# Middle attention with the position bias and the maximum's subtraction added in PSUM by TensorE, and the range of its output taken per tile

### Which function is being tuned?

```python
def fake_quant(x, bits=8):
    qmax = 2.0 ** bits - 1.0
    mn, mx = (jnp.min(x), jnp.max(x))          # over the whole tensor
    scale = (mx - mn) / qmax + 1e-12
    zp = jnp.round(-mn / scale)
    return (jnp.clip(jnp.round(x / scale) + zp, 0.0, qmax) - zp) * scale
...
        kr = jnp.repeat(k, H // G, axis=1)
        att = jnp.einsum('bhqd,bhkd->bhqk', q, kr) / jnp.sqrt(jnp.float32(hs))
        att = att + fire_bias(T, fire_w1, fire_b1, fire_w2, fire_b2, fire_c, fire_L)
        causal = jnp.tril(jnp.ones((T, T), bool))
        att = jnp.where(causal, att, -jnp.inf)
        att = jax.nn.softmax(att, axis=-1)
        att = fake_quant(att)
        vr = jnp.repeat(fake_quant(v), H // G, axis=1)
        y = jnp.einsum('bhqk,bhkd->bhqd', att, vr)
        y = fake_quant(y)
```

### What was edited?

The bias is divided by the score scale sS, bounded below by -1e30, and split into three bf16 parts (once, before stage B, on VectorE, in seven dependent steps of 1024 columns each). For every half tile TensorE adds the three parts into the bank through an identity matrix (128x512 bf16, six matmuls a tile) ahead of the score matmuls. VectorE takes the maximum straight from PSUM, in bf16; TensorE adds its negative into the bank (one 128x512 bf16 matmul a half); ScalarE's exponential reads PSUM with the scale sS. The multiplication by 1/sum moves from VectorE to GpSimd, the factor 255 to ScalarE; the copy of the values out of PSUM moves from ScalarE to VectorE; the three subtractions of MAGIC become one instruction. The range of the output is taken per tile in stage B (two 128x128 reductions), and over the 32 results afterwards. The order of the pieces and the planned beat of stage B are new.

```diff
-        ("quantise", 0, dict(act=17.492, dve=0.000)), ("shift0", 0, dict(dve=20.776, pool=53.541)),
...
+        ("quantise", 0, dict(act=0.000, dve=12.582)), ("own", 0, dict(pool=2.965)), ("centre", 0, dict(act=7.744)),
...
-BEAT = {PH_A: 17.500, PH_M0: 1.600, PH_Q: 3.000, PH_B: 8.300, PH_C: 14.000, PH_M1: 2.900}
+BEAT = {PH_A: 17.500, PH_M0: 1.600, PH_Q: 3.000, PH_B: 6.700, PH_C: 14.000, PH_M1: 2.900}
...
+        bias_bf = w["f0_w1"][:, 0:24 * T].bitcast(BF16).rearrange("p (i h k) -> p i h k", i=3, k=T)
...
-                if name in ("shift0", "shift1"):
+                if name in ("normalise0", "normalise1"):
...
-                    pool.wait_ge(S["shift"][t], at("shift", 0, f"max{n}"))
+                    pool.wait_ge(S["soft"][t], at("soft", 0, f"inv{n}"))
...
-                    nc.gpsimd.tensor_tensor(pv, pv, rmax[:, t, 8 * n:8 * n + 8].unsqueeze(2).broadcast_to([P, 8, T]),
-                                            ALU.subtract)\
+                    nc.gpsimd.tensor_tensor(pv, pv, rinv[:, t, 8 * n:8 * n + 8].unsqueeze(2).broadcast_to([P, 8, T]),
+                                            ALU.mult)\
...
+                    act.wait_ge(S["att_ps"][t], at("att_ps", use, "low" + n))
+                    nc.scalar.activation(P_(t)[:, mine], (lo if n == "0" else hi)(t)[:, 0:half], ACT.Exp,
+                                         scale=sS[:, :] if quantised else float(C // heads) ** -0.5)\
...
-                    nc.scalar.activation(P_(t)[:, mine], P_(t)[:, mine], ACT.Copy, bias=MAGIC)\
+                    nc.scalar.activation(P_(t)[:, mine], P_(t)[:, mine], ACT.Identity, scale=QMAX, bias=magic[:, :])\
...
-                    for i in range(3):
-                        nc.scalar.activation(qkvq[:, t, i], qkvq[:, t, i], ACT.Copy, bias=-MAGIC)\
-                            .then_inc(S["quant"][t], 1)
+                    nc.scalar.activation(qkvq[:, t], qkvq[:, t], ACT.Copy, bias=-MAGIC).then_inc(S["quant"][t], 1)
...
+                    if phase == PH_B:
+
+                        for n in range(2):
+                            for i in range(3):
+                                nc.tensor.matmul(bank[2 * t + n][:, :], ident_bf[:, :],
+                                                 bias_bf[:, i, 8 * n:8 * n + 8, :],
+                                                 start=i == 0, stop=False, skip_group_check=True)
...
+            pe.wait_ge(stat_dve, STAT_BIAS)
             run(pe, "pe", PH_B, stage_b)
...
-                    if phase == PH_B:
-                        nc.vector.scalar_tensor_tensor(mine, ps, sS[:, :], bias[:, 8 * n:8 * n + 8, :],
-                                                       ALU.mult, ALU.add).then_inc(S["soft"][t], 1)
-                        v.wait_ge(S["soft"][t], at("soft", 0, f"biased{n}"))
-                        nc.vector.tensor_reduce(most, mine, AX.X, ALU.max).then_inc(S["shift"][t], 1)
-                    else:
-                        nc.vector.tensor_reduce(rmax_bf[:, t, n * hh:(n + 1) * hh], ps, AX.X, ALU.max)\
-                            .then_inc(S["shift"][t], 1)
+                    nc.vector.tensor_reduce(rmax_bf[:, t, n * hh:(n + 1) * hh], ps, AX.X, ALU.max)\
+                        .then_inc(S["shift"][t], 1)
...
+            link(nc.vector.reciprocal(per_sS[:, :], sS[:, :]))
+            link(nc.vector.tensor_scalar(bias[:, :, :], bias[:, :, :], per_sS[:, :], NEG, ALU.mult, ALU.max))
+            for i in range(3):
+                link(nc.vector.tensor_copy(bias_bf[:, i], bias[:, :, :]))
+                if i < 2:
+                    link(nc.vector.tensor_tensor(bias[:, :, :], bias[:, :, :], bias_bf[:, i], ALU.subtract))
...
+                if name == "values":
+                    v.wait_ge(S["att_ps"][t], at("att_ps", 0, "proj"))
+                    for odd in range(2):
+                        half = slice(64 * odd, 64 * odd + 64)
+                        ins = nc.vector.tensor_copy(
+                            vblocks(t, 16)[half, :, :, 9 * odd:9 * odd + 8],
+                            hi(t)[half, 2 * P:3 * P].rearrange("p (b j d) -> p b j d", b=2, d=8))
+                    ins.then_inc(S["v"][t], 1)
...
-                    v.wait_ge(S["soft"][t], at("soft", 0, "inv" + n))
-                    nc.vector.scalar_tensor_tensor(pv, pv, QMAX, rinv[:, t, heads].unsqueeze(2)
-                                                   .broadcast_to([P, 8, T]), ALU.mult, ALU.mult)\
-                        .then_inc(S["soft"][t], 1)
...
+                if name == "range":
+                    tile = qkv[:, 0, bass.ds(r * (G * P) + t * P, P)]
+                    here = bass.ds(r * G + t, 1)
+                    v.wait_ge(S["o"][t], at("o", 0, "done"))
+                    nc.vector.tensor_reduce(rng[:, here, 0:1].rearrange("p a i -> p (a i)"), tile, AX.X, ALU.max)
+                    nc.vector.tensor_reduce(rng[:, here, 3:4].rearrange("p a i -> p (a i)"), tile, AX.X, ALU.min)\
+                        .then_inc(S["ranged"][t], 1)
...
-            ranges(qkv[:, 0, :], qkv[:, 0, :], 1, 6, 7)
+            ranges(rng[:, :, 0:1].rearrange("p n i -> p i n"), rng[:, :, 3:4].rearrange("p n i -> p i n"), 1, 6, 7)
```

More of the change, by code:

```diff
@@ L62 @@
     "att_ps": {PH_A: seq(3, "k", "proj", "side", "scores", "low0", "low1", "pT0", "pT1", "o"), PH_Q: seq(1, "proj"),
-               PH_B: seq(1, "proj", "side", "scores", "pT0", "pT1", "o"),
+               PH_B: seq(1, "proj", "side", "scores", "low0", "low1", "pT0", "pT1", "o"),
                PH_C: seq(1, "k", "proj", "side", "scores", "low0", "low1", "pT0", "pT1", "o")
@@ L88 @@
     "conv": {PH_C: seq(3)},
-    "quant": {PH_B: [(i, e) for e in "abc" for i in range(3)], PH_C: seq(1, "a", "b", "c")},
-    "soft": {PH_B: seq(1, "biased0", "biased1", "sum0", "inv0", "normed0", "sum1", "inv1", "normed1")},
+    "quant": {PH_B: [(i, e) for e in "ab" for i in range(3)] + [(0, "c")], PH_C: seq(1, "a", "b", "c")},
+    "soft": {PH_B: seq(1, "sum0", "inv0", "sum1", "inv1")},
     "rounded": {PH_B: seq(1, "0", "1")},
@@ L104 @@
     "stored": {PH_A: seq(1), PH_Q: seq(1)},
-    "ranged": {PH_Q: seq(1)},
+    "ranged": {PH_Q: seq(1), PH_B: seq(1)},
     "slot_in": {PH_M0: seq(1), PH_M1: seq(1)},
@@ L116 @@
 COUNTED = {PH_M0: 2, PH_M1: 26 + 2 + 2}
-STAT_Y = 15
+STAT_QKV = 12
+STAT_BIAS = STAT_QKV + 7
+STAT_Y = STAT_BIAS + 3
 W0, D0 = C, C + 1
@@ L194 @@
     PH_B: [
-        ("quantise", 0, dict(act=17.492, dve=0.000)), ("shift0", 0, dict(dve=20.776, pool=53.541)),
[L196 to L201, removed]
+        ("quantise", 0, dict(act=0.000, dve=12.582)), ("own", 0, dict(pool=2.965)), ("centre", 0, dict(act=7.744)),
+        ("values", 0, dict(pe=14.305, dve=20.804)), ("normalise0", 0, dict(dve=29.982, pool=19.874, act=27.485)),
+        ("scores", 0, dict(pe=20.619)), ("shift0", 0, dict(dve=26.413, pe=21.995)),
+        ("normalise1", 0, dict(dve=30.881, pool=22.728, act=29.113)), ("shift1", 0, dict(dve=27.299, pe=23.773)),
+        ("softmax0", 0, dict(act=24.908)), ("softmax1", 0, dict(act=26.203)),
+        ("turn0", 0, dict(pe=29.703, act=32.439)), ("turn1", 0, dict(pe=32.039, act=33.442)),
+        ("weigh", 0, dict(pe=34.492, dve=42.054)), ("range", 0, dict(dve=43.054))],
     PH_C: [
@@ L398, in decoder_kernel @@
         sS = sb("sS", [P, 1])
+        per_sS = sb("per_sS", [P, 1])
         bank = [ctx.enter_context(nc.psum_tensor(f"bank{i}", [P, 512], F32)) for i in range(2 * G)]
+        bias_bf = w["f0_w1"][:, 0:24 * T].bitcast(BF16).rearrange("p (i h k) -> p i h k", i=3, k=T)
         def lo(t):
@@ L474, in phase_over @@
                 engine.wait_ge(S[last][t], total(last, phase))
-                if phase == PH_Q:
-                    engine.wait_ge(S["ranged"][t], total("ranged", PH_Q))
+                if phase in (PH_Q, PH_B):
+                    engine.wait_ge(S["ranged"][t], total("ranged", phase))
         @block.sync
@@ L658, in own_b @@
             def own_b(at, t):
-                pool.wait_ge(S["quant"][t], at("quant", 1, "c"))
+                pool.wait_ge(S["quant"][t], at("quant", 0, "c"))
                 nc.gpsimd.tensor_tensor(*own_keys(t, 16, qkvq[:, t, 1]), ALU.mult).then_inc(S["kblk"][t], 1)
@@ L866, in attention_stage @@
                 if name in ("softmax0", "softmax1"):
-                    if quantised:
-                        act.wait_ge(S["pool_x"][t], at("pool_x", 0, n))
-                    else:
[L870 to L873, removed]
+                    act.wait_ge(S["att_ps"][t], at("att_ps", use, "low" + n))
+                    nc.scalar.activation(P_(t)[:, mine], (lo if n == "0" else hi)(t)[:, 0:half], ACT.Exp,
+                                         scale=sS[:, :] if quantised else float(C // heads) ** -0.5)\
                         .then_inc(S["probs"][t], 1)
                 if name in ("normalise0", "normalise1"):
-                    act.wait_ge(S["soft"][t], at("soft", 0, "normed" + n))
-                    nc.scalar.activation(P_(t)[:, mine], P_(t)[:, mine], ACT.Copy, bias=MAGIC)\
```

(25 more changed lines are left out.)

### What does the profiler show before the change?

How to read it: one execution, slowest core, us unless ns; L and a number is a source line. 1 busy time by engine, 2 the same in 40 slices (tenths; PEclk the granted TensorE clock), 3 DMA queues, 4 the chain that set the end, 5 groups by cost and what they waited for, 6 DMA issues and landing times.

```text
span 1802.8 us, 47732 instructions
## 1 busy us (share of the span) xinstructions
PE 1503.4 (83%) x16142; PEld 1087.7 (60%) x16142; DVE 1125.0 (62%) x3474; ACT 892.4 (49%) x2463; POOL 1028.8 (57%) x1979
## 2 busy tenths in 40 slices
PE   4998988989899975884648888849988989888598
PEld 2676666666666644663635556636665666565498
DVE  2456555556555635335879999846767766674586
ACT  3465655555465633661247777614544444443232
POOL 5455757657476645887844444314555545653476
PEclk9999999989899976997855555558989888896699
DMA  7000000000000002323300000000000000000221
GB/s 199 6 11 11 27 14 22 18 17 23 11 25 14 18 14 62 88 83 99 91 5 2 0 0 0 1 18 11 13 21 20 20 15 17 21 12 10 65 70 50
DMA packets 78878, 55.14 MB, mean 31 GB/s; under 512 B 17505, under 2 KB 74465, under 8 KB 78241
## 3 DMA queue, kind: packets, MB, share of 16 engines
q1 hardware_dynamic: 69696, 37.45, 7.8%
q0 software_dynamic: 7040, 15.56, 2.6%
q10 hardware_dynamic: 2016, 0.35, 0.1%
HBM read 31.45 MB, written 21.86 MB: 30 GB/s over the span
## 4 chain that ended last, share of the span: by engine, by line
PE 53%; POOL 17%; DVE 13%; issue 10%; ACT 3%; DMA 2%; SPq 1%; DVEq 0%; POOLq 0%; ACTq 0%
PE bank L1050 12%; PE bank L1073 9%; PE bank L1083 8%; PE bank L1152 4%; PE bank L999 4%; POOL rstd L640 3%; POOL scratch_out L725 3%; PE bank L1061 3%; POOL h L646 2%; PE bank L1092 2%; PE bank L1161 2%; PE bank L1022 2%; PE bank L992 2%; PE bank L1211 1%; POOL scratch_rows L701 1%
## 5 line engine op out<-in xcount | busy, mean ns | idle before, releaser
L1327 DVE TENSOR_REDUCE rmax_bf<-bank 128x8 bf16<-128x512 f32 (+1 forms) x320 | 196.1, 630 | 215.6 <-PE bank L1050 215.6
L1073 PE MATMUL bank<-ident,big 128*128 128x128 f32 x1408 | 262.5, 325 | 23.7 <-ACT big L871 21.2
L637 POOL TENSOR_TENSOR veps<-mv,eps 128x1 f32<-128x1 f32 (+1 forms) x256 | 49.1, 192 | 389.2 <-DVE mv L1295 378.7
L1083 PEld LDWEIGHTS bank<-vb,big 128*64 128x64 f32 x5632 | 214.5, 161 | 48.1 <-issue 28.7
L881 ACT ACTIVATE big<-bank 128x512 f32<-128x512 f32 (+1 forms) x384 | 209.6, 563 | 54.0 <-PE bank L1073 49.9
L1083 PE MATMUL bank<-vb,big 128*64 128x18 f32 (+1 forms) x5632 | 231.7, 230 | 4.3 <-ACT big L881 4.2
L1050 PE MATMUL bank<-kown,qk 32*64 32x256 f32 (+1 forms) x2560 | 216.6, 410 | 18.2 <-ACT vb L861 2.7
L871 ACT ACTIVATE big<-bank 128x512 f32<-128x512 f32 (+1 forms) x320 | 173.1, 554 | 109.3 <-PE bank L1061 108.4
L1073 PEld LDWEIGHTS bank<-ident,big 128*128 128x128 f32 x1408 | 197.1, 168 | 49.1 <-ACT big L871 32.7
L640 POOL TENSOR_TENSOR rstd<-veps,minus_half 128x1 f32<-128x1 f32 (+1 forms) x256 | 159.5, 623 | 20.1
L1050 PEld LDWEIGHTS bank<-kown,qk 32*64 32x64 f32 x2560 | 71.8, 141 | 150.4 <-PE bank L1050 86.7
(11 more groups left out here) (274 smaller groups left out, 3427.6 us busy)
## 6 DMA issues: line engine op xcount, KB each, us to landing
slot_rows<-scratch_rows SPq DMA_DIRECT2D x72, 65.0 KB
slot_rows<-scratch_rows SPq DMA_DIRECT2D x36, 128.5 KB
ctxin<-in_ctx SPq DMA_DIRECT2D x64, 64.0 KB, 2.0
scratch_mid<-xres SPq DMA_DIRECT2D x64, 64.0 KB, 1.6
xin<-scratch_mid SPq DMA_DIRECT2D x64, 64.0 KB, 1.7
big<-scratch_out SPq DMA_DIRECT2D x64, 64.0 KB, 1.9
w_f_w<-in_f_w SPq DMA_DIRECT2D x3, 1024.0 KB, 7.2
xin<-in_x SPq DMA_DIRECT2D x32, 64.0 KB, 2.8
```

The lines of the kernel that those rows point to most:

```text
L1073: last = nc.tensor.transpose(bank[2 * t + n][:, c * P:(c + 1) * P], P_(t)[:, j * P:(j + 1) * P], ident[:, :])
L1083: last = nc.tensor.matmul(lo(t)[64 * b:64 * b + 64, j * W:(j + 1) * W], PT(t)[:, j * P + 64 * b:j * P + 64 * b + 64], vb[:, b, j], start=T ...
L1327: nc.vector.tensor_reduce(rmax_bf[:, t, n * hh:(n + 1) * hh], ps, AX.X, ALU.max)\
```

### How fast was the old version?

| what | value |
|---|---|
| time, median of 3 | 1800.83 us (1795.67 to 1802.89) |
| the profiled execution: own time, span | 1804.59 us, 1802.8 us |
| busy shares of the span | PE 83%, VectorE 62%, GpSimd 57%, ScalarE 49% |
| first and last start of L1322 (one per half tile, 64 in all) | 932.2 us, 1162.5 us |
| whole-tensor range after stage B, L1596 and L1597 | 1175.10 to 1183.97 us, 4.42 us each |
| first transpose of stage C (L992 on the chain) | 1187.38 us |

### What happened to the run time?

New time over old: 0.974, so faster.

The changed kernel takes 1754.68 us (median of 4 runs, 1749.95 to 1756.19) against 1801.86 us (median of 4, 1795.67 to 1803.23): a ratio of 0.974, 95% interval 0.9711 to 0.977. The profiled execution took 1756.19 us with a span of 1754.4 us.

A forecast was written before the change was run, and what follows sets the result against it. The prediction took VectorE to pace stage B before and TensorE after, at about 6.3 us a tile. Its terms summed as 1801 - 35 - 8 + 6 = 1764 us, range 1738 to 1795.

The forecast's parts named there:

- Who paced the stage before: Stage B: VectorE sets the pace at 7.4 us a tile, busy 93%, against TensorE's 89% at clock 0.50.
- The clock would rise under the added matmuls: Stage B: a TensorE that never pauses should look like stage A, 94% busy at clock 0.97, instead of 0.50.
- My strongest way to the other side: Stage B: clock stays at 0.50, TensorE needs about 9.8 us a tile, kernel about 1876 us; slower by over 0.5%: 0.09.
- Who would pace the stage after: Stage B: TensorE paces at about 6.3 us a tile with small gaps, 32 x (7.4 - 6.3) = 35 us saved.
- its old work at the high clock: TensorE in stage B: existing work shrinks from 6.6 to about 4.1 us a tile, by the score matmuls' ratio 0.59.
- eight bf16 matmuls: TensorE in stage B: eight added 128x512 matmuls a tile, at 0.25 to 0.39 us each, add 2 to 2.6 us.
- less 3.0 and plus 1.1: VectorE in stage B: loses biased eviction and normalising product, gains value copies and reductions; 7.4 becomes about 5.4 us a tile.
- The range per tile: End of stage B: two 4096-column reductions, 8.8 us on the chain, leave some 0.6 us behind: 8 us saved.
- The start of the stage: Ahead of stage B's first clamp and TensorE work: bias preparation takes about 7 us on VectorE, 6 us lost.
- The estimate's sum: Whole kernel: 35 us saved in stage B's tiles, 8 saved by the range, 6 lost to bias preparation, giving 1764 us.

### Why was the prediction right, and where it was not?

I forecast 1764 us (1738 to 1795) and 1754.68 was measured. Direction and size hold. Of the steps beneath them, the engine that sets the pace was wrong both before and after the change. That the total came so near is in part luck: TensorE's work a tile was put too high and VectorE's too low, and VectorE's real pace (6.07 us a tile) fell close to the 6.3 that I had for TensorE.

**The main cause.** The middle attention stage became 50 us shorter (268.6 to 218.3 us), because two limits that stood close together were lifted at once: TensorE's low clock, and VectorE's work (6.9 us a tile before, 5.8 after). A tile took 7.4 us before. With only matmuls added to the kernel before, so that TensorE's clock rose from 0.50 to 1.00, the stage was 8.7 us shorter and a tile 7.0 us, VectorE being busy 97%. With the whole change except the bias matmuls, the clock was 0.58, TensorE was busy 94%, a tile took 6.67 us and the stage was 28 us shorter than before. With everything, 6.07 us a tile and 50 us. Part of those 28 us comes from a wait of TensorE that the change removes, 0.77 us a tile for ScalarE's copy of the values; what the move of this copy is worth by itself was not measured.

**Who paced the stage before: wrong.** I said VectorE, from its 93% busy against TensorE's 89%. The chain of waits over 90 us of the stage is TensorE's for 90%, at a clock of 0.50, with a wait of 0.77 us a tile for ScalarE's copy of the values: 6.7 + 0.77 = 7.46 us. VectorE was second, 0.4 us behind.

**The clock would rise under the added matmuls: right.** It is 0.97 in the stage (2.4 GHz nearly throughout), where it was 0.50 (1.2 GHz). The score matmuls keep TensorE busy 37.7 / 28.5 = 1.32 us a tile, 2.26 before: a ratio of 0.59, as I had taken it from the first stage. My strongest way to the other side, a clock that stays at 0.50, did not happen. That the added matmuls hold the clock up is shown both ways: adding eight a tile to the kernel before raised it to 1.00; taking the six of the bias out of the changed kernel dropped it to 0.58, and the stage was 22 us longer in the profiled execution (21 us between the medians). The Trainium skill (TensorE: Matmul & The Clock Gate, "What's actually happening") says of the clock that activity releases the throttle; that agrees with both runs. The clock of the rows does not go with the busy share: TensorE was busy 89% at 0.50 and 79% at 1.00.

**Who would pace the stage after: wrong.** I said TensorE, at 6.3 us a tile, as the sum of its old work at the high clock (4.1 us) and eight bf16 matmuls (2 to 2.6 us). Group by group both terms came true: the old matmuls take (37.7 + 36.0 + 29.8 + 12.7) / 28 = 4.15 us, the eight (43.7 + 22.3) / 28 = 2.36 us. But these groups overlap, and TensorE is busy only 154.03 / 28 = 5.5 us a tile. Adding the terms was the error. (The 2 to 2.6 was loosely worked out too: the rows that I took it from give 0.32 and 0.39 us for one such matmul, which is 2.6 to 3.1 for eight; the 0.25 behind the 2 is in none of them.) VectorE paces, with 161.21 / 28 = 5.8 us of work and few gaps. I had 5.4 for it, and had started from the 7.4 us between two tiles and not from VectorE's own 185.51 / 27 = 6.9 us of work. From that, less 3.0 and plus 1.1, it would have been 5.0. The missing term is told below. With TensorE's work unchanged and VectorE's three clamps merely moved in its order, the kernel took 1731.59 us, a ratio to before of 0.957 in place of 0.974, and a tile took 5.38 us, which is TensorE's work with hardly a gap. With the per-tile range taken off VectorE the kernel took 1742.96 us, a ratio of 0.9645, though the long reductions were back.

**The term of VectorE that was missing.** The change gives GpSimd a product that starts when VectorE's reciprocal is done, exactly where VectorE goes on to its clamps. Three clamps beside two such products took 1.76 us, alone 0.85: 0.9 us a tile, of the size of one GpSimd product (1.04 us). In the run with the clamps moved to where GpSimd is idle, their mean fell from 633 to 340 ns. The Trainium skill (SBUF — State Buffer, "Who interferes with whom") names a port pair that VectorE's tensor_scalar in a two-port mode and GpSimd take whole, one locking the other out, while a tensor_reduce never contends. The trace agrees in both: clamps were held up, and the sum, a reduction that also ran beside the products, took 0.63 us there and 0.68 alone. Whether the clamp runs in that mode, the trace does not show.

**The range per tile: right for the end, blind for the stage.** From the last output tile's start to the last rounding constant the path fell from 11.5 to 4.2 us, 7.3 saved where I had 8. But with TensorE as the limit, the two reductions a tile counted for nothing. VectorE was the limit, and they cost more than the 7.3 us they save: without them a tile took 0.7 us less and the stage was 11.9 us shorter, the long reductions included.

**The start of the stage.** The bias preparation took 5.65 us (I had 7, with 6 lost) and put the first score matmul 5.1 us later, counted from the start of the stage. Yet the first output tile came 32.6 us into the stage, 34.7 before: the shorter path of the first tile gave that back. The estimate's sum was -35 - 8 + 6; the trace has -40.9 in the time between tiles (31 intervals between the first and the last output tile, 7.17 and 5.85 us on average, a little less than in the middle of the stage), -7.3 at the end and -2.1 at the start.

### What carries over to other kernels?

When two engines are both near 90% busy, ask the chain of waits which one paces before costing a change: here the clock alone was worth 9 us of the stage, the change without the matmuls that raise the clock 28, and all of it 50. Busy times of single groups overlap, so their sum (6.5 us a tile for TensorE) can be well above what the engine needs (5.5). Work added to TensorE can save time when it lifts the clock, so weigh added matmuls at the clock they will run at, and removed ones too. Work moved to GpSimd is free only as long as it does not hold up VectorE: beside GpSimd's products three clamps took 0.9 us a tile more, and changing their place in VectorE's order gave that back.

### What did the runs show of the hardware that was not expected?

- A stage with TensorE busy 89% of the time ran at a clock of 0.50, steadily for 200 us, and one with eight 128x512 bf16 matmuls more a tile was busy 79% at 1.00.
- A VectorE clamp of 128x128 f32 took 0.34 us, and up to 1.08 us in the changed kernel, where it runs beside GpSimd's 128x512 products.
- GpSimd's own product for the keys (128x512 f32, the same instruction) took 1.49 us before and 1.04 us after the change, where it starts at another point of VectorE's order. Whether a VectorE instruction held it up before, and which, was not tried.
